# GpSimd takes seven input-gate multiplications from VectorE, and the instruction order is redone

## What was changed

The multiplication of the input gate by the inverse denominator, `i_by_den(n)`, moves from VectorE to GpSimd for n = 0 to 6; that of n = 7 stays on VectorE with a semaphore of its own. GpSimd does the seven ahead of its DMA issues. The order is redone on VectorE, on TensorE in the gates, and on ScalarE in a few places; the tables for layer 1 put pieces and the x1 splits at other slots.

```diff
-                       {3: ((2, 0),), 4: ((2, 1),)},
-                       {1: ((3, 0), (3, 1))},
+                       {1: ((2, 0),), 2: ((2, 1),)},
+                       {1: ((3, 0),), 2: ((3, 1),)},
...
-        PIECES = [{27: 1, 29: 4, 31: 3},
-                  {23: 4, 27: 4, 29: 11, 31: 5},
-                  {15: 5, 19: 2, 23: 5, 26: 5, 29: 3, 31: 4},
-                  {11: 2, 15: 4, 19: 3, 23: 5, 27: 2, 31: 8},
...
+        PIECES = [{23: 1, 27: 4, 28: 2, 31: 1},
+                  {15: 4, 19: 4, 23: 6, 25: 1, 26: 3, 29: 2, 31: 4},
+                  {15: 4, 19: 2, 20: 1, 23: 4, 25: 6, 27: 2, 28: 1, 31: 4},
+                  {11: 2, 15: 3, 17: 2, 19: 2, 23: 6, 27: 2, 31: 7},
...
+            def i_by_den(n):                      # on GpSimd
+                pool.wait_ge(inv_ready, n + 1)
+                nc.gpsimd.tensor_tensor(q_s[:, chunk_of(n)], q_s[:, chunk_of(n)], den[:, n % RING], ALU.mult)\
+                    .then_inc(i_inv_ready, 1)
...
-            for c in CAND_ORDER:
-                whole_x(c)
-            for c in range(NCH - 1):
-                for th in range(2):
-                    out_sum(c, th)
+            i_by_den(0)
...
+            i_by_den(6)
+            whole_x(0)
+            whole_x(1)
+            whole_x(2)
+            whole_x(6)
+            out_sum(0, 0)
+            whole_x(3)
+            out_sum(0, 1)
...
+            nc.scalar.preload_act_table_set("sigmoid_and_others")
             split_x(0)
...
+            inverses((1, 2,))
             split_x(4)
-            inverses((1, 2,))
             sigmoids(3)
+            split_x(5)
             split_w(2)
             layer1_weight()
             first_state()
-            split_x(5)
...
-            nc.scalar.preload_act_table_set("sigmoid_and_others")
             sigmoids(7)
...
             suffix(6, 1)
+            suffix(6, 0)
+            by_suffix(6)
             ratio(7)
-            suffix(6, 0)
-            i_by_den(7)
             suffix(7, 7)
             suffix(7, 6)
             suffix(7, 5)
-            by_suffix(6)
             suffix(7, 4)
             suffix(7, 3)
+            i_by_den_late(7)
...
             by_suffix(5)
-            decay(2, 0)
             moved_product(2)
-            decay(2, 1)
-            prefix(2, 0)
-            by_suffix(4)
...
+            chain(2, 0, 8)
+            plus_decay(2, None)
+            decay(3, 0)
+            first_layer(2, None)
+            by_suffix(4)
```

More of the change, by code:

```diff
@@ L92, in build @@
         i_inv_ready = sem("i_inv_ready")
+        i_inv_late_ready = sem("i_inv_late_ready")
         q_ready = sem("q_ready")
@@ L195, in build @@
                       {},
-                      {7: 1, 15: 3, 19: 1, 23: 3}]
-        PIECES = [{27: 1, 29: 4, 31: 3},
[6 rows of a table removed]
+                      {7: 3, 15: 1, 19: 1, 23: 3}]
+        PIECES = [{23: 1, 27: 4, 28: 2, 31: 1},
[6 rows of a table added]
                   {}]
@@ L211, in x1_count, with i_scaled @@
             return 2 * c + th + 1 if c < 2 else 3 + c
+        POOLED = 7
+        def i_scaled(engine, n):
+            if n < POOLED:
+                engine.wait_ge(i_inv_ready, n + 1)
+            else:
+                engine.wait_ge(i_inv_late_ready, n - POOLED + 1)
         block = ctx.enter_context(nc.Block())
@@ L276, in out_sum @@
                                     accum_op=ALU.add).then_inc(o_sum[c % 2][th], 16)
-            for c in CAND_ORDER:
-                whole_x(c)
-            for c in range(NCH - 1):
-                for th in range(2):
-                    out_sum(c, th)
+            i_by_den(0)
+            i_by_den(1)
+            i_by_den(2)
+            i_by_den(3)
+            i_by_den(4)
+            i_by_den(5)
+            i_by_den(6)
[6 more added lines that the diff above has]
+            out_sum(0, 1)
+            whole_x(5)
+            whole_x(4)
+            whole_x(7)
+            out_sum(1, 1)
+            out_sum(1, 0)
+            out_sum(2, 0)
+            out_sum(2, 1)
+            out_sum(3, 0)
+            out_sum(3, 1)
+            out_sum(4, 0)
+            out_sum(4, 1)
+            out_sum(5, 0)
+            out_sum(5, 1)
+            out_sum(6, 0)
+            out_sum(6, 1)
         @block.scalar
@@ L363, in move_candidate @@
                 if MOVED_TO[c] == "den 3":
-                    act.wait_ge(i_inv_ready, NCH)
+                    i_scaled(act, NCH - 1)
                     act.wait_ge(u_ready, NCH)
                 if MOVED_TO[c] == "den 2":
-                    act.wait_ge(i_inv_ready, NCH - 1)
+                    i_scaled(act, NCH - 2)
                     act.wait_ge(u_ready, NCH - 1)
@@ L442, in denominator @@
                 if n >= RING:
-                    dve.wait_ge(i_inv_ready, n - RING + 1)
+                    i_scaled(dve, n - RING)
                     dve.wait_ge(u_ready, n - RING + 1)
@@ L451, in ratio, with i_by_den_late @@
                 nc.vector.tensor_tensor(r_d[:, c + 1], r_d[:, c + 1], den[:, n % RING], ALU.mult).then_inc(u_ready, 1)
-            def i_by_den(n):
+            def i_by_den_late(n):
                 dve.wait_ge(inv_ready, n + 1)
                 nc.vector.tensor_tensor(q_s[:, chunk_of(n)], q_s[:, chunk_of(n)], den[:, n % RING], ALU.mult)\
-                    .then_inc(i_inv_ready, 1)
+                    .then_inc(i_inv_late_ready, 1)
             def by_suffix(n):
                 c = chunk_of(n)
-                dve.wait_ge(i_inv_ready, n + 1)
+                i_scaled(dve, n)
                 dve.wait_ge(suf_steps, T * (n + 1))
@@ L512, in moved_product @@
                 dve.wait_ge(cand_moved, 2 * MOVED_ORDER.index(c) + 2)
-                dve.wait_ge(i_inv_ready, NCH - c)
+                i_scaled(dve, NCH - 1 - c)
                 if NCH - 1 - c in scaled:
@@ L519, in by_suffix_first @@
             def by_suffix_first(th):
-                dve.wait_ge(i_inv_ready, NCH)
+                i_scaled(dve, NCH - 1)
                 dve.wait_ge(suf_steps, T * NCH)
@@ L561, in plus_decay @@
                 if c < RING:
-                    dve.wait_ge(i_inv_ready, NCH - RING + c + 1)
+                    i_scaled(dve, NCH - RING + c)
                     dve.wait_ge(u_ready, NCH - RING + c + 1)
@@ L651, in _ @@
             ratio(0)
-            i_by_den(0)
             suffix(0, 7)
-            chunk_split(3)
             suffix(0, 6)
@@ L658, in _ @@
             suffix(0, 3)
+            denominator(1)
+            chunk_split(3)
+            denominator(2)
             suffix(0, 2)
-            denominator(1)
-            denominator(2)
             suffix(0, 1)
@@ L664, in _ @@
             by_suffix(0)
+            ratio(1)
+            suffix(1, 7)
             chunk_split(4)
-            ratio(1)
-            ratio(2)
-            suffix(1, 7)
             suffix(1, 6)
@@ L673, in _ @@
             suffix(1, 2)
+            ratio(2)
             suffix(1, 1)
             suffix(1, 0)
+            denominator(3)
+            chunk_split(5)
             suffix(2, 7)
+            suffix(2, 6)
             weight_split(2)
-            i_by_den(1)
-            chunk_split(5)
-            suffix(2, 6)
             suffix(2, 5)
             suffix(2, 4)
+            denominator(4)
+            chunk_split(6)
             suffix(2, 3)
             suffix(2, 2)
-            denominator(3)
-            denominator(4)
-            chunk_split(6)
+            by_suffix(1)
             suffix(2, 1)
-            i_by_den(2)
             suffix(2, 0)
-            layer1_weight_rest()
             ratio(3)
-            by_suffix(1)
             suffix(3, 7)
@@ L696, in _ @@
             suffix(3, 5)
-            i_by_den(3)
             suffix(3, 4)
@@ L701, in _ @@
             suffix(3, 1)
+            suffix(3, 0)
             ratio(4)
-            suffix(3, 0)
             suffix(4, 7)
+            layer1_weight_rest()
             suffix(4, 6)
             suffix(4, 5)
+            suffix(4, 4)
             chunk_split(7)
-            suffix(4, 4)
-            denominator(5)
-            denominator(6)
             suffix(4, 3)
@@ L713, in _ @@
             suffix(4, 1)
-            i_by_den(4)
             suffix(4, 0)
+            denominator(5)
+            denominator(6)
             ratio(5)
+            ratio(6)
             suffix(5, 7)
@@ L719, in _ @@
             suffix(5, 5)
-            ratio(6)
             suffix(5, 4)
@@ L725, in _ @@
             suffix(5, 0)
-            i_by_den(5)
             suffix(6, 7)
             suffix(6, 6)
+            suffix(6, 5)
+            suffix(6, 4)
             denominator(7)
-            suffix(6, 5)
-            i_by_den(6)
-            suffix(6, 4)
             suffix(6, 3)
@@ L756, in _ @@
             plus_decay(0, 0)
+            by_suffix_first(1)
+            decay(0, 4)
             prefix(0, 3)
-            decay(0, 4)
+            decay(0, 5)
             first_layer(0, 0)
-            by_suffix_first(1)
-            decay(0, 5)
```

(102 more changed lines are left out.)

## The program it belongs to

```python
# x: (64, 64, 256) = batch, time, feature; cond: (64, 256); float32
def layer0(x, h0, W_f, b_f, W_i, b_i, W_h, b_h):
    f = sigmoid(x @ W_f.T + b_f)
    i = sigmoid(x @ W_i.T + b_i)
    s = f + i + 1e-8
    cand = x @ W_h.T + b_h
    new = (i / s) * cand                       # the input gate by the inverse denominator
    log_cum = cumsum(log(f / s + 1e-8), axis=1)
    scaling = exp(log_cum[:, -1:] - padded(log_cum)[:, :-1])   # product of the later ratios
    return cumsum(scaling * new, axis=1) + exp(log_cum) * h0[:, None]

def layer1(x, h0, Wx, Wh, b):
    step: h = tanh(x_t @ Wx + b + h @ Wh)      # 64 steps, one after the other
    return all h

x = x + layer0(x, cond, ...)
return x + layer1(x, cond, ...)
```

## Where the time went without the edit

| | |
|---|---|
| Time, median of 3 runs | 182.83 us (182.75 to 182.91) |
| Profiled execution, its own time | 182.59 us |
| Span of that execution | 180.7 us |
| TensorE busy | 169.9 us, 94% |
| VectorE busy | 139.3 us, 77% |
| ScalarE busy | 112.8 us, 62% |
| GpSimd busy | 24.4 us, 14% |
| Mean granted TensorE clock | 0.993 |

### Profiler output for the unedited kernel

The page is one execution under the profiler, slowest core; times in us unless marked ns, Lnnn a source line. Parts: engine busy times, 40 slices in busy tenths (PEclk is TensorE's granted clock), DMA queues, the critical chain, the costliest instruction groups (busy, mean ns, idle before and its releaser), DMA issues.

```text
span 180.7 us, 3032 instructions
## 1 busy us (share of the span) xinstructions
PE 169.9 (94%) x1107; PEld 151.7 (84%) x1107; DVE 139.3 (77%) x297; ACT 112.8 (62%) x231; POOL 24.4 (14%) x28
## 2 busy tenths in 40 slices
PE   6889999899999999999999999899999999999990
PEld 6768878668888888886898889799999999999980
DVE  0053559799999989999999999999999999840131
ACT  3218996999999899855533363635655564744450
POOL 1000000000100011233020220222202222221100
PEclk9999999999999999999999999999999999999997
DMA  4995430440060060899804214328496978849426
GB/s 113 237 270 150 120 102 14 116 118 0 4 118 0 0 116 0 160 189 190 160 4 60 39 19 62 58 42 132 75 132 106 138 110 122 137 74 152 73 50 188
DMA packets 34991, 17.84 MB, mean 99 GB/s; under 512 B 27232, under 2 KB 32800, under 8 KB 34976
## 3 DMA queue, kind: packets, MB, share of 16 engines
q0 software_dynamic: 4960, 7.87, 26.7%
q1 hardware_dynamic: 28928, 9.77, 25.0%
q10 hardware_dynamic: 1088, 0.00, 0.4%
HBM read 5.57 MB, written 4.19 MB: 54 GB/s over the span
## 4 chain that ended last, share of the span: by engine, by line
PE 68%; ACT 14%; DVE 10%; issue 3%; DMA 2%; SPq 0%
PE ps L1100 33%; PE ps L1071 10%; PE ps L958 6%; PE ps L964 6%; PE ps L960 6%; PE ps L1079 4%; PE ps L949 4%; ACT den L318 3%; DMA x_rows<-in_x 2%; DVE suf L484 2%; ACT den L321 2%; ACT L315 2%; ACT x_hi L295 2%; ACT L310 1%; DVE r_d L451 1%
## 5 line engine op out<-in xcount | busy, mean ns | idle before, releaser
L1100 PE MATMUL ps<-h_t,wh_f 128*128 128x128 f32 x504 | 69.5, 279 | 1.5 <-ACT h_t L346 1.4
L1100 PEld LDWEIGHTS ps<-h_t,wh_f 128*128 128x128 f32 x504 | 62.4, 191 | 4.8 <-ACT h_t L346 3.6
L346 ACT ACTIVATE h_t<-ps,bias 128x64 f32<-128x64 f32 x112 | 32.7, 315 | 40.2 <-PE ps L1100 36.6
L958 PE MATMUL ps<-x_hi,wt_lo 128*128 128x512 f32 x96 | 38.2, 398 | 1.3 <-ACT r_d L310 0.7
L960 PE MATMUL ps<-x_hi,wt_hi 128*128 128x512 f32 x96 | 37.4, 390 | 0.0
L964 PE MATMUL ps<-x_lo,wt_hi 128*128 128x512 f32 x96 | 29.7, 391 | 0.0
L275 POOL DMA_DIRECT2D den<-h_t x14 | 16.7, 1195 | 64.8 <-ACT h_t L346 64.8
L958 PEld LDWEIGHTS ps<-x_hi,wt_lo 128*128 128x128 f32 x96 | 18.0, 188 | 5.6 <-issue 2.1
L964 PEld LDWEIGHTS ps<-x_lo,wt_hi 128*128 128x128 f32 x96 | 17.9, 188 | 4.1 <-DVE x_lo L431 0.3
L960 PEld LDWEIGHTS ps<-x_hi,wt_hi 128*128 128x128 f32 x96 | 18.0, 188 | 3.5
L552 DVE SCALAR_TENSOR_TENSOR r_d<-r_d 128x128 f32<-128x128 f32 x64 | 18.1, 283 | 0.2
(11 more groups left out here) (71 smaller groups left out, 221.0 us busy)
## 6 DMA issues: line engine op xcount, KB each, us to landing
x_rows<-in_x SPq DMA_DIRECT2D x16, 256.0 KB, 4.0
x_lo<-x_hi POOLq DMA_DIRECT2D x8, 512.0 KB, 5.0
den<-h_t POOLq DMA_DIRECT2D x14, 256.0 KB, 4.0
out_x<-x_rows SPq DMA_DIRECT2D x50, 64.0 KB, 2.2
out_x<-x_rows SPq DMA_DIRECT2D x2, 256.0 KB, 3.7
out_x<-x_rows SPq DMA_DIRECT2D x2, 192.0 KB, 2.7
h_t<-in_L_cond_W_f SPq DMA_DIRECT2D x1, 256.0 KB, 4.5
h_t<-in_L_cond_W_i SPq DMA_DIRECT2D x1, 256.0 KB, 6.2
```

The lines of the kernel that those rows point to most:

```text
L346: nc.scalar.activation(h, z, ACT.Tanh, bias=bias[:, 3, a:a + 1]).then_inc(h_ready, 1)
L958: last = nc.tensor.matmul(to, w_lo[:, dk, rows], x_hi[:, c, dk], start=dk == 0, stop=False, skip_group_check=True)
L1100: return nc.tensor.matmul(bank[:, :, cols(t // 2)], wh_f[:, dk, a * P:(a + 1) * P], twice, start=False, stop=dk == 1, skip_group_check=True)
```

## On the chip

Run time went up by 6.0%.

The changed kernel took 193.74 us (192.5 to 194.5, 4 runs) where the kernel before took 182.79 us in the same comparison: a ratio of 1.0601, with a 95% interval of 1.0544 to 1.0659. It is 11 us slower, outside the forecast of 179.8 us (177.8 to 182.6).

The account below looks back on a forecast made before the run. The prediction took TensorE to hold layer 0, not VectorE alone, and summed removed waits: 0.5 + 0.5 + 1.5 + 0.5 = 3.0 us, so 182.83 - 3.0 = 179.8 us, between 177.8 and 182.6 us.

Parts of the forecast that it names:

- the cost of GpSimd's multiplications: Seven multiplications moved to GpSimd, spread over more than 40 us of layer 0; the sum has no term for them.
- no use of the results close behind: Layer 0 on GpSimd: the products are not needed soon, so 26 us for seven multiplications fit into more than 40 us.
- three times 1.22 us for one multiplication: GpSimd in layer 0: one multiplication at three times VectorE's 1.22 us, 3.7 us, or 26 us for seven; no row for it.
- mutual slowing in SBUF: GpSimd and VectorE slow each other, VectorE loses more than 8.5 us, x1 comes late: 184.0 us; chance of slower 0.13.
- layer 0 is held by TensorE: Layer 0, 70 to 80 us: TensorE busy 10.00 of 10.00 us, VectorE 9.76, so not held by VectorE alone.
- the 8.5 us would not come off as such: Layer 0: the 7 x 1.22 = 8.5 us leaving VectorE only remove waits at which VectorE was last.
- The predicted 3.0 us for the rest: Whole kernel: waits removed at layer 1's start, in layer 0's TensorE holes and in layer 1, 3.0 us in sum.
- an earlier start of layer 1: Ahead of layer 1: 0.5 us from TensorE's wait for x1 and 0.5 us from its holes in layer 0.
- the 0.5 us for TensorE's wait for x1: Start of layer 1: x1 of chunk 0 comes over a microsecond earlier, but ScalarE's last candidate limits the gain to about 0.5 us.
- The other 0.5 us: Layer 0, 30 to 40 us: half of TensorE's 0.96 us of holes, waiting for VectorE's and ScalarE's splits, comes back.
- The 2.0 us for layer 1: Layer 1: earlier x1 lets pieces go into pauses between steps; about 1.5 us in chunk 1, 0.5 us in chunks 2 and 3.
- The 2.14 us pause at one tanh: Layer 1: x1 of chunk 2 came late, its 24 pieces were bunched, 11 at one slot, and the tanh behind waited 2.14 us.

## Afterwards

### Why the prediction was wrong

**The main cause: GpSimd's multiplications stop VectorE.** The input gate's multiplication by the inverse denominator reads two SBUF operands on GpSimd, and each time one of them ran, VectorE's next operation with two SBUF operands stood still until it ended. A suffix step of 0.29 us took 2.33 to 2.49 us (once, behind the split of x, 1.31 us), and a ratio (the forget gate times the same inverse) of 1.22 us took 3.4 us. In the sum the suffix steps and ratios grew by 13.8 us, against 8.5 us that the seven multiplications had cost on VectorE. With GpSimd's multiplications cut to one column, and nothing else changed, the kernel fell from 193.74 to 180.87 us. With them on GpSimd in the old order and with the old tables it took 193.54 us, against 182.31 us for the kernel before in the same comparison. So moving the work is enough for the whole loss. The new order by itself is no gain with all the work on VectorE (186.17 us), but on top of the moved work it changed nothing clear of the noise: 193.74 against 193.54 us.

**Where the prediction failed.** The step that failed is the cost of GpSimd's multiplications: the sum put it at nothing, and it was 13.8 us of VectorE's time and 12.9 us of the kernel's. The prediction judged GpSimd by when its results are needed ("no use of the results close behind") and so took a slow engine for a free one. The multiplications need not be late to do harm. In the trace of the changed kernel GpSimd started four times, once with one multiplication and three times with two in a row, and each time together with a ratio, released by the same inverse; behind the ratio stand suffix steps, a serial chain on which the rest of layer 0 hangs. The prediction took three times 1.22 us for one multiplication, a factor that no row gave, so 26 us for seven; measured, they lasted 21.8 us with their own waiting, under an engine that had been busy 9.76 of 10.00 us near the end of layer 0. It had no term for what VectorE can do in that time. It did name this way to lose, mutual slowing in SBUF, and called it the strongest, but gave it 184.0 us, about 1 us above the kernel before, where the loss was 11 us, and a chance of slower of only 0.13.

**How the loss becomes larger than the stalls less the gain.** 13.8 - 8.5 = 5.3 us more work on VectorE, but layer 1 started 10.3 us later. The two parts are not worth the same. The 8.5 us spared were worth little, as TensorE held layer 0: with the multiplications cut to one column the time fell by only 1.4 us. The stalls counted almost in full: from that run to the changed kernel VectorE was busy 13.6 us longer up to its first x1 (71.94 against 58.39 us) and idle 1.8 us less, and the first x1 came 11.8 us later (96.19 against 84.39 us). VectorE's order is fixed: a denominator behind stalled suffix steps comes late, ScalarE waits for it (4.72 us ahead of the last one, 7.9 us in all, against 0.6 us before), and TensorE waits for the candidates that ScalarE moves out behind it (3.8 us in two waits, none before). TensorE, starved, was granted less clock: 0.56 from 41.2 to 45.1 us, after it had waited 2.83 us for a split of x, and 0.50 from 96.2 to 99.0 us, after 4.2 us in which it was busy 1.20 us. On the chain that ended last eight product times between 41.6 and 45.1 us took 3.4 us instead of 8 x 0.23 = 1.8 us, and the eight projections at the start of layer 1 1.71 us instead of 0.89 us, together about 2.4 us. Of these, 1.6 us lie ahead of layer 1; the 0.8 us behind its start do not show in the end (94.9 us from the first x1 to the end of the span, 94.8 us before), as the new tables gave back some there: 94.4 us with one column.

**What was right, and what it was worth.** That layer 0 is held by TensorE and that the 8.5 us would not come off as such: with GpSimd's work nearly free the kernel took 180.87 us, 1.4 us less than before, with TensorE busy 10.00 of 10.00 us from 40 to 80 us and VectorE down to 6.74 of 10.00 us from 60 to 70 us. The predicted 3.0 us for the rest were too much even then.

The first ratio and the first tanh, in the kernel before and then with one column (start, us):

```profile
22.32 1.23 DVE L451 TENSOR_TENSOR r_d<-r_d,den 128x1024 f32<-128x1024 f32 x1 [2.24 <-ACT den L321]
88.30 0.76 ACT L346 ACTIVATE h_t<-ps,bias 128x64 f32<-128x64 f32 x2 [1.26 <-PE ps L1100]
...
21.65 1.23 DVE L492 TENSOR_TENSOR r_d<-r_d,den 128x1024 f32<-128x1024 f32 x1 [2.24 <-ACT den L362]
87.02 0.76 ACT L387 ACTIVATE h_t<-ps,bias 128x64 f32<-128x64 f32 x2 [0.84 <-PE ps L1133]
```

The first tanh came 1.28 us earlier, but 0.67 us of that stood already at the first ratio, ahead of any of the moved work; with GpSimd only writing, the two are 0.70 and 0.12 us. That leaves 0.6 us for an earlier start of layer 1, against the 1.0 us predicted. Of this, the 0.5 us for TensorE's wait for x1 is borne out in size: the wait of 0.52 us is gone. The other 0.5 us, half of TensorE's 0.96 us of idle time between 30 and 40 us, is not: it was busy 8.81 us there with one column and with GpSimd only writing, against 9.04 us before. The 2.0 us for layer 1, from spreading the pieces of its projection, did not come either. Chunk 1 of layer 1 went from 11.71 to 11.37 us, 0.34 us instead of 1.5 us, and chunks 2 and 3 together gained 0.15 us instead of 0.5 us. The 2.14 us pause at one tanh did go away, but TensorE had been busy 11.33 of 11.71 us in that chunk; a pause of ScalarE while TensorE works through a bunch of pieces is not free time, and with the pieces spread out other steps of the chunk became longer. TensorE's idle time in the chunk, 0.38 us, would have been a nearer bound than the pause. That it was this idle time that came back is not shown: with one column TensorE was still idle for 0.56 us of the chunk.

**What was stopped and what was not.** Under a GpSimd multiplication a suffix step, which has two operands in SBUF, took 2.33 us; under a GpSimd fill, which only writes, it took 0.29 us; and the split of x, which has one operand in PSUM, took its usual 1.21 us in the one place where it ran under a multiplication. The Trainium skill's page "SBUF — State Buffer", section "Who interferes with whom", says that a VectorE instruction with two SBUF inputs contends with a GpSimd instruction that reads SBUF, not with one that only writes it, and that one with at most one SBUF input, outside VectorE's 2-port modes, does not contend with GpSimd. The trace agrees on all three counts. A multiplication of 128 x 1024 took 2.4 us on GpSimd with nothing in its way and 1.22 us on VectorE. The Trainium skill's page "GPSIMD Engine Reference", section "Elementwise — side-by-side cycle accounting", has GpSimd 1.96 times slower than VectorE for an elementwise addition of two tensors at 2048 elements, and the trace, at 1024, agrees.

### What to carry to other kernels

Moving a two-operand elementwise operation between SBUF tiles from VectorE to GpSimd is not offloading when VectorE's own work has two SBUF operands: here each of the seven cost VectorE about 2.0 us to save 1.2 us. Ask first what VectorE will run during the moved operation. The one operation here that reads PSUM was not held up by a multiplication, and a GpSimd fill of 0.96 us, which only writes, held up nothing. And when an engine's pause is to be given back, look first at how idle the engine is that the pause waits for: here a pause of 2.14 us was worth 0.34 us, with TensorE idle for 0.38 us of that chunk.

### What the runs showed that was not expected

- Where both have such work waiting, the two engines take turns, instruction by instruction: from 54.49 us on, ratio, multiplication, one suffix step, multiplication, then free running. Two multiplications in a row cost two stalls of 2.1 us there, with one 0.29 us step between them.
- The exclusion works both ways. A one-column multiplication on GpSimd, released together with a ratio, lasted 1.22 us, as long as the ratio; a fill of 1024 columns, released the same way, lasted 0.96 us.
- A GpSimd multiplication of 128 x 1024 lasted 2.41 us when nothing held it, and up to 3.44 us when it first stood behind a ratio, so its mean of 3131 ns is partly waiting. VectorE's waiting, too, stands in the duration of the operation held up (496 ns instead of 289 ns in the mean), not in its idle time.
